# Delta rule: state and output products ordered by the row count of their weights, the state accumulated beside the output

## What was changed

The semaphore `s_prod` goes away. The products with weights on 128 rows, of output and of state, are issued right after L1071, all of one kind together, and open their accumulation; the products with `IM` and `QeT` close it later, also each kind together. The new state no longer lies in banks 4 and 5 but in the second half of banks 6 and 7, whose first half holds the output. The copy of the state waits for the end of all products (`o_prod`), and is two instructions of 64 partitions each, one for each bank. The output's copy on ScalarE now also waits for `S_ready`.

```diff
@@ -863,7 +863,7 @@
         names = ("consts", "more", "eyes_in", "cleared", "kk_prod", "A_ready", "outer_ready", "row_ready", "diag_ready",
                  "z1_prod", "z1_ready", "x1_prod", "x1_ready", "z2_prod", "z2_ready", "x2_prod", "x2_ready",
                  "kq_prod", "attn_ready", "k_turned", "ktok_ready", "v_turned", "vtok_ready", "rhs_ready",
-                 "wu_prod", "wu_ready", "pm_prod", "pm_ready", "s_prod", "S_ready", "o_prod", "o_ready")
+                 "wu_prod", "wu_ready", "pm_prod", "pm_ready", "S_ready", "o_prod", "o_ready")
         sem = {n: ph.sem(n) for n in names}
         k_first, qkv_in = ([ph.sem(f"{n}{i}") for i in range(3)] for n in ("k_first", "qkv_in"))
         x_out, x_in, t_out, v_stored, stored = ([ph.sem(f"{n}{i}") for i in range(2)] for n in ("x_out", "x_in", "t_out", "v_stored", "stored"))
@@ -872,7 +872,7 @@
         quad = lambda bank, u: ps[:, bank + u // 4, (u % 4) * P:(u % 4 + 1) * P]
         by_head = lambda bank, u, w=P: ps[:, bank + u % 2, (u // 2) * w:(u // 2 + 1) * w]
         heads_of = lambda z: z.rearrange("p (s a) c -> p a s c", a=2)
-        state = lambda lo, hi: ps[lo:hi, 4:6, 2 * (P + DK):BANK].rearrange("p a (s c) -> p a s c", s=2)
+        state = lambda u: ps[(u % 2) * DK:(u % 2 + 1) * DK, 6 + u % 2, (U // 2 + u // 2) * DK:(U // 2 + u // 2 + 1) * DK]
         round_of = lambda c: max(r for r in range(4) if ROUNDS[r] <= c)
         banks_of = lambda bank: ps[:, bank:bank + 2, :].rearrange("p a (s c) -> p (a s) c", c=P)
         small = lambda lo, hi, bank, w: ps[lo:hi, bank, 0:U * w].rearrange("p (u c) -> p u c", c=w)
@@ -1070,6 +1070,14 @@
                         at = (i % 2) * (P + DK)
                         mm = pe.matmul(ps[po:po + DK, 4 + i // 2, at:at + P + DK], wu[:, u, 0:DK], ak[:, u], start=True, stop=True)
                     mm.then_inc(sem["pm_prod"], 1)
+                    if t:
+                        pe.wait_ge(sem["o_ready"], t)
+                    for u, i, po in units:
+                        pe.matmul(by_head(6, u, DK), ak[:, u, 0:P], wu[:, u, DK:], start=(i == 0 or not t), stop=not t)
+                    for u, i, po in units:
+                        mm = pe.matmul(state(u), ak[:, u, P:], wu[:, u, DK:], start=not t, stop=not t)
+                    if not t:
+                        mm.then_inc(sem["o_prod"], 1)
                     if not last:
                         z2(t + 1)
                     if t + 2 < C:
@@ -1077,20 +1085,12 @@
                     if not last:
                         x2(t + 1)
                     pe.wait_ge(sem["pm_ready"], t + 1)
-                    for u, i, po in units:
-                        out = state(po, po + DK)[:, i // 2, i % 2]
-                        mm = pe.matmul(out, ak[:, u, P:], wu[:, u, DK:], start=True, stop=not t)
-                        if t:
-                            mm = pe.matmul(out, IM[po:po + DK, i], old[po:po + DK, i], start=False, stop=True)
-                    mm.then_inc(sem["s_prod"], 1)
                     if t:
-                        pe.wait_ge(sem["o_ready"], t)
-                    for u, i, po in units:
-                        out = by_head(6, u, DK)
-                        mm = pe.matmul(out, ak[:, u, 0:P], wu[:, u, DK:], start=True, stop=not t)
-                        if t:
-                            mm = pe.matmul(out, QeT[po:po + DK, i], old[po:po + DK, i], start=False, stop=True)
-                    mm.then_inc(sem["o_prod"], 1)
+                        for u, i, po in units:
+                            pe.matmul(state(u), IM[po:po + DK, i], old[po:po + DK, i], start=False, stop=False)
+                        for u, i, po in units:
+                            mm = pe.matmul(by_head(6, u, DK), QeT[po:po + DK, i], old[po:po + DK, i], start=False, stop=i == U // 2 - 1)
+                        mm.then_inc(sem["o_prod"], 1)
                     if t + 2 < C:
                         turns(t + 2)
 
@@ -1166,6 +1166,7 @@
                     act.wait_ge(sem["o_prod"], t + 1)
                     if t >= 2:
                         act.wait_ge(stored[t % 2], 16 * B * (t // 2))
+                    act.wait_ge(sem["S_ready"], t + 1)
                     act.copy(heads_of(O[t % 2][:]), ps[:, 6:8, 0:U // 2 * DK].rearrange("p a (s d) -> p a s d", d=DK)).then_inc(sem["o_ready"], 1)
                     if t + 2 < C:
                         tokens(t + 2)
@@ -1237,10 +1238,11 @@
                         diagonal(t + 2)
                     if t < SUBST_SLOTS:
                         substitute(1, n[2 * t + 1], n[2 * t + 2])
-                    v.wait_ge(sem["s_prod"], t + 1)
-                    if t:
-                        v.wait_ge(sem["o_prod"], t)
-                    v.tensor_copy(halves(St[(t + 1) % 2]), state(0, P)).then_inc(sem["S_ready"], 1)
+                    v.wait_ge(sem["o_prod"], t + 1)
+                    for a in range(2):
+                        rows = slice(a * DK, (a + 1) * DK)
+                        ins = v.tensor_copy(St[(t + 1) % 2][rows], ps[rows, 6 + a, U // 2 * DK:].rearrange("p (i d) -> p i d", d=DK))
+                    ins.then_inc(sem["S_ready"], 1)
 
 
 def fir_phase(nc, tag, vrow_d, a, outs):
```

## What the kernel has to compute

```python
A = jnp.where(tril_strict, kb @ jnp.swapaxes(k, -1, -2), 0.0)
inv = solve_triangular(eye + A, jnp.broadcast_to(eye, A.shape), lower=True)
u = inv @ v
w = inv @ kb
def step(S, xs):
    q_i, k_i, u_i, w_i = xs
    attn = jnp.where(tril, q_i @ jnp.swapaxes(k_i, -1, -2), 0.0)
    u_adj = u_i - w_i @ S
    o_i = q_i @ S + attn @ u_adj
    S = S + jnp.swapaxes(k_i, -1, -2) @ u_adj
    return (S, o_i)
```

## The kernel as it stood

| what | us |
|---|---|
| time, median of 3 runs (5563.13 to 5568.7) | 5563.5 |
| time of the profiled execution | 5565.2 |
| its span in the trace | 5563.4 |
| granted TensorE clock over the span, share of full | 0.813 |
| L1060 in the loop, start of the first and of the last record | 494.5 and 889.0 |
| start of L1060 in two steps that follow each other | 725.62 and 751.73 |
| stretch 715 to 739: TensorE busy, of 24.00 | 23.59 |
| same stretch: VectorE, ScalarE busy | 3.89, 5.79 |
| stretch 520 to 545 (an early step): TensorE, VectorE busy, of 25.00 | 24.58, 13.01 |
| state copy L1243, mean of 16 | 0.423 |

### Profiler output for the unedited kernel

One profiled execution on the slowest core, in us unless ns is written; L12 is line 12 of the kernel. 1 busy time (PEld: TensorE's weight loads), 2 busy tenths in 40 slices (PEclk: granted clock), 3 DMA queues, 4 the chain that ended last, 5 costly groups with the idle time before them and its releaser, 6 DMA issues. The chain is left out here.

```text
span 5563.4 us, 69977 instructions
## 1 busy us (share of the span) xinstructions
PE 3961.8 (71%) x22220; PEld 2320.7 (42%) x22220; DVE 2686.6 (48%) x3946; ACT 1849.5 (33%) x3142; POOL 1776.3 (32%) x2443
## 2 busy tenths in 40 slices
PE   3665997565538505599999999999999842038898
PEld 2235886532427403244444444444444322015454
DVE  3636210177310053566666666666667555951111
ACT  0301221111101102266666666666666600000111
POOL 0000000022020200266666666666666600000343
PEclk7856665576569858799999999999999965569999
DMA  4033224821144354776666676666666431020443
GB/s 131 30 120 87 73 60 97 253 71 46 47 162 151 109 177 154 240 230 213 212 215 212 209 220 212 214 216 207 210 215 216 150 95 61 0 72 31 112 112 79
DMA packets 550366, 795.76 MB, mean 143 GB/s; under 512 B 101857, under 2 KB 444542, under 8 KB 545675
## 3 DMA queue, kind: packets, MB, share of 16 engines
q1 hardware_dynamic: 507785, 715.51, 40.5%
q10 hardware_dynamic: 26914, 51.12, 3.5%
q0 software_dynamic: 15360, 25.00, 2.1%
HBM read 451.33 MB, written 339.53 MB: 142 GB/s over the span
## 5 line engine op out<-in xcount | busy, mean ns | idle before, releaser
L2083 ACT ACTIVATE att_PT<-att_ps 128x512 f32<-128x512 f32 x2048 | 1178.0, 596 | 682.8 <-PE att_ps L2026 641.4
L2026 PE MATMUL att_ps<-att_Q,att_K 105*128 105x512 bf16 (+7 forms) x2048 | 697.5, 348 | 138.5 <-ACT att_PT L2083 105.4
L2133 DVE TENSOR_REDUCE att_mh<-att_ps 128x1 f32<-128x768 f32 (+6 forms) x832 | 525.6, 657 | 385.0 <-PE att_ps L2005 377.4
L2005 PE MATMUL att_ps<-att_K,att_Q 111*128 111x512 bf16 (+7 forms) x2752 | 677.7, 329 | 0.2 <-DVE att_mh L2136 0.2
L2127 DVE TENSOR_REDUCE att_mh<-att_ps 128x1 f32<-128x1024 f32 x448 | 547.6, 1222 | 265.0 <-PE att_ps L2005 264.3
L2035 PE MATMUL att_ps<-att_PT,att_V 128*32 128x512 f32 x4096 | 557.8, 617 | 0.8 <-ACT att_PT L2083 0.8
L2227 POOL TENSOR_TENSOR att_stage<-att_stage,att_one 128x256 f32<-128x256 f32 x512 | 314.2, 614 | 570.4 <-ACT att_stage L2099 549.6
L2026 PEld LDWEIGHTS att_ps<-att_Q,att_K 105*128 105x128 bf16 (+1 forms) x2048 | 202.6, 99 | 637.5 <-ACT att_PT L2083 534.4
L2198 POOL TENSOR_TENSOR att_near<-att_near,att_nm 128x384 f32<-128x384 f32 (+1 forms) x512 | 398.7, 800 | 0.0
L514 PE MATMUL moe_ps<-moe_xT,moe_win 128*128 128x256 f32 (+1 forms) x1024 | 345.4, 496 | 44.3 <-ACT moe_xT L538 44.3
L2099 ACT COPY att_stage<-att_ps 128x512 f32<-128x512 f32 x512 | 297.8, 582 | 47.4 <-PE att_ps L1980 47.2
(11 more groups left out here) (333 smaller groups left out, 5879.4 us busy)
## 6 DMA issues: line engine op xcount, KB each, us to landing
att_band<-att_sheared SPq DMA_DIRECT2D x512, 384.0 KB, 4.2
att_sheared<-att_stage SPq DMA_DIRECT2D x475, 384.0 KB, 3.0
moe_win<-in_l_w SPq DMA_DIRECT2D x32, 1024.0 KB, 5.3
att_sheared<-att_stage SPq DMA_DIRECT2D x37, 512.0 KB, 3.5
moe_wout<-in_l_w SPq DMA_DIRECT2D x16, 1024.0 KB, 8.5
att_Q<-q ACTq DMA_DIRECT2D x186, 64.0 KB, 3.8
att_K<-k ACTq DMA_DIRECT2D x186, 64.0 KB, 3.7
fir_band<-in_fir_bands ACTq DMA_DIRECT2D x16, 576.0 KB, 8.6
```

Source lines behind the costliest of these rows:

```text
L2005: mm = pe.matmul(bank[:, lo * P:hi * P], Q[b][0:rows, i * P:(i + 1) * P], K[b][0:rows, (j0 + lo) * P:(j0 + hi) * P], start=not adds, stop= ...
L2026: mm = pe.matmul(bank[:, lo * P:hi * P], K[p][0:rows, j * P:(j + 1) * P], Q[p][0:rows, (4 * q + lo) * P:(4 * q + hi) * P], start=True, sto ...
L2083: act.activation(PT[:, n % PTS, :], ps[:, 4 + n % 2, :], ACT.Exp, scale=SCALE).then_inc(sem["pt"], 1)
L2133: v.reduce_max(mh[:, i, at:at + 1], cols_of(x, y), AX.X)
```

## Forecast, written ahead of the run

The prediction took TensorE to bound the 16-step loop: 6.4 us gained per step less about 1 for copies, 5.4 us in 15 steps, 81 us, less about 3 for early steps, 78 us off: 5485 us, range 5450 to 5518.

## Timing with the edit

Run time went down by 2.4%.

| | before | after |
|---|---|---|
| time, median of 4 runs, us | 5563.3 | 5428.6 |
| ratio, 95% interval | | 0.9761, 0.9744 to 0.9778 |
| span of the profiled execution, us | 5563.4 | 5425.2 |
| granted clock over the span | 0.813 | 0.828 |
| first to last record of L1060, us | 494.5 to 889.0 | 493.4 to 759.8 |

The profiled executions differ by 138.2 us, and 394.5 - 266.4 = 128.1 us of that lie between the first and the last record of L1060: nearly all of it comes from the loop.

A forecast was written before the change was run, and what follows sets the result against it.

The forecast's parts named there:

- TensorE sets the pace of the loop: In the 16-step delta-rule loop TensorE idles well under 1 us of a 26.1 us step, so its savings shorten the span directly.
- The cost of the unmixed groups: State and output products sorted by kind in the loop: 1.5, about 1.9, 1.1 and 1.1 us, together 5.6 for 13.9.
- With the clock as mixed as before: In the loop, the four groups (5.6 us at full clock, about 11 at half) take 7.5 us, gaining 6.4 per step.
- full clock throughout: Case for the loop in which the sorted products always run at full clock: a gain of about 110 us.
- The exposed state copies: Two state copies after the products hold the transposes L1001: about 1 us per step, about 3 us more for early steps.
- The slower case: Loop alternation costs nothing, groups stay 13.9 us, exposed copies and substitution add time: 5594 us; chance of slower 0.03.

## Review

### Why the prediction was right in direction and wrong in size

**Main cause of the outcome.** Taking weights on 128 rows and on 64 rows of the array in turn is what cost the time, and issuing each kind together is the whole gain. It works in two ways: the products themselves take less time at the same clock, and TensorE is granted the full clock far more of the time (0.87 of full speed over the loop, in place of 0.66). With the alternation put back, and all else of the change kept, the kernel took 5581.3 us (ratio to before 1.001); with the grouping as the only edit to the kernel before it took 5404.7 us (0.9695). With the alternation kept but the partner product taken from a unit four further on, so that no product adds into the words that its neighbour of the other kind has just written, it took 5583.2 us; so it is the change from one kind to the other and not the accumulation. That the number of rows is what matters in the change of kind, and not the tensors read, was not tested by itself. The Trainium skill, page "TensorEngine Tiling (Array Packing)", section "Tiling Modes", says that changing the tiling mode drains the engine. The trace agrees in that every change costs time: 32 records of state products took 4.10 us when the kind changed after every second record and 1.23 us when grouped, both at full clock. The grouped order has 14 changes of kind fewer, so one costs about 2.87 / 14 = 0.2 us.

**TensorE sets the pace of the loop: right.** The prediction took what TensorE saves straight off the span. The profiled executions differ by 138.2 us, and 128.1 of these came off between the first and the last record of L1060, the first large product of each step.

**The cost of the unmixed groups: a term that was mis-sized.** The prediction put 5.6 us at full clock for the four groups, from groups that move 128 or 192 columns. At full clock they took 4.2 us. The state's 128-row group was put at 1.5 us and took 0.61; its 64-row group was put at 1.1 and took 0.66. The groups they were priced from move more columns than the 64 of these products. The two output groups were priced well: 1.9 and 1.1 us forecast, 1.93 and 1.01 measured.

**"With the clock as mixed as before": wrong, and the larger part of the miss.** This is the step that failed. By it the prediction raised the 5.6 us to 7.5 us and left the rest of the step as it was. The granted clock over the loop rose from 0.66 to 0.87, and to 0.91 with the grouping alone. Before, the output products ran at half clock, 9.5 us in a late step (739.30 to 748.84 us, where the prediction has 9.8); after, they ran at full clock in 2.94 us. The work behind them gained too. These are its rows before:

```profile
739.30 0.43 PE L1090 MATMUL delta_ps<-delta_WU,delta_AK 128*128 128x64 f32 x2
739.66 0.62 PE L1092 MATMUL delta_ps<-delta_S,delta_QeT 64*128 64x64 f32 x2
...
748.84 1.11 PE L1001 MATMUL delta_ps<-delta_ident,delta_k 128*128 128x128 f32 x4
749.75 1.06 PE L1001 MATMUL delta_ps<-delta_ident,delta_v 128*128 128x128 f32 x4
750.74 1.06 PE L1011 MATMUL delta_ps<-delta_TT,delta_A 32*32 32x32 f32 x32
751.73 3.78 PE L1060 MATMUL delta_ps<-delta_RV,delta_TT 128*128 128x128 f32 x16
```

The account of a late step, 26.1 us before and 16.5 us after:

| part | us |
|---|---|
| state products, 4.11 to 1.27, both at full clock | -2.8 |
| output products at full clock: 16 x 0.36 = 5.8 (an estimate from the first two records before, 739.30 to 739.66) to 2.94 | -2.8 |
| output products: 9.5 mostly at half clock to those 5.8 | -3.8 |
| transposes and first inversion product: 2.89 at half clock to 1.64 at full | -1.2 |
| TensorE idle before the transposes, for the state copies | +1.4 |
| the rest of the step | -0.4 |
| sum | -9.6 |

About 5.0 of the 9.6 us are clock. Of what the prediction missed in this step, 7.5 - 5.6 = 1.9 us for the groups and 1.2 us for the work behind them are clock, and 5.6 - 4.2 = 1.4 us is the mis-sized term. Not every step gained as much: the mean is 128.1 / 15 = 8.5 us. The prediction named full clock throughout as a case of about 110 us and gave it no weight in the sum; with the cheaper groups it went past even that.

That the grouping brings the clock back is shown: with the alternation back it was 0.68, with the grouping alone 0.91, while TensorE was busy 94% of the loop (380.5 of 405.0 us) and 92% (213.4 of 233.0 us). How the chip comes to grant less to the alternating products is not shown. That TensorE now idles a little in each step, waiting for the copies, is not the reason: without this wait the clock over the loop was 0.88.

**The exposed state copies: right in kind, too small.** The prediction had 1 us in each of 15 steps and 3 us for the early ones, 18 us. The wait was 1.3 us in most late steps and up to 5.6 us in an early one, where VectorE has its substitution ahead of the copies; 36.2 us in all, of which 16.4 us fell in the first three of the 14 waits. Taking the wait away gave 5406.5 us, 36 us less by the ratios. So the new place beside the output gives back a fifth of what the grouping gains, for nothing in return: grouping alone, in the old banks, waited 8.7 us there.

The wait may also have cost clock in the late steps, which the prediction did not consider. In the changed kernel the clock fell to half, for example, as the wait at 692.8 to 694.1 us ended; from 600 to 725 us it was 0.92 on average, and 1.00 in the same stretch of the kernel without the wait. The windows before and after that fall:

```profile
693.00:693.80 0.80, 0.00 (x0) 0.00 (x0) 0.76 (x3) 0.00 (x0) 0.00 (x0) 1.00 0.00 0
694.20:700.00 5.80, 5.80 (x54) 5.41 (x55) 0.00 (x0) 2.41 (x5) 2.04 (x2) 0.50 0.28 82
```

Over the early steps it was the other way about (493 to 600 us: 0.79 with the wait, 0.72 without), so this is the reading of one execution of each. What is firm is the lower time: 36 us less, by the two intervals about 22 to 50.

**The slower case,** that the alternation costs nothing and the exposed copies make the kernel slower, did not come: with the alternation put back and the exposed copies kept, the kernel took 1.001 of the time before, and without the alternation 0.9761.

### What to carry to other kernels

In a list of small TensorE products, look for neighbours whose weights lie on different numbers of rows; where such neighbours alternate, try sorting by kind within each set of accumulations (open each bank once with the first kind, close it with the second) before touching anything else. Cost the sorted group from a row with the same column count and the same pattern of array quarters, and ask what the granted clock does in the stretch, since here it carried about half of the gain of a late step. When two results are put into the same banks, their readers also wait for the last product of both: check that a copy which was hidden does not come to stand before the next work of the busy engine.

### What the runs showed of the hardware that was not expected

- 64x64 products with 64 columns took 41 ns per record (0.66 us for 16) where neighbours lie in opposite quarters of the array (the 64-row state products after the change), and 67 ns (1.07 us for 16, the block inversion's L1035 in the kernel before, from 734.12 us to the next group at 735.19) where all lie in the same quarter.
- In the kernel before, the clock fell from 1.00 to 0.50 in the middle of alternating products, with TensorE busy all the time. In one step this came among the output products: it was 1.00 from 735.20 to 739.30 us, 0.76 from 739.30 to 740.20 and 0.50 from there to 749.00. In another it came among the state products, 128x64 against 64x64:

```profile
656.50:657.50 1.00, 1.00 (x10) 0.76 (x8) 0.97 (x3) 0.00 (x0) 0.00 (x0) 1.00 0.85 236
658.20:660.00 1.80, 1.80 (x11) 1.32 (x10) 0.00 (x0) 0.00 (x0) 0.00 (x0) 0.50 0.02 6
```

- It made no difference whether the state groups of both row halves wrote to one bank (1.23 us for 32 records, grouping alone) or to a bank for each half (1.27 us, the change).
